# A mixture-of-experts tail under one condition on a count of choices, with the output stored one stage earlier

## The diff under test

`attend_top` stores `out` from `h`, a quarter for each sequence once its residual is added, and then the class tokens. Behind the last search it counts, over all tokens, the choices below 8: three operations of DVE, a matmul against ones, and a copy into `c.hits`. The stages `dispatch`, `run_selu_experts` and `gather_experts` become one stage, `last_experts`, in which each engine reads `c.hits` and does its part only where it is above zero. Inside that condition stand the former bodies; the buffers of dispatch and gather are laid into buffers of the expert stage, and `out` is stored a second time.

```diff
-def attend_top(c, tag, w_in, w_out, gate, idx, weight):
+def attend_top(c, tag, w_in, w_out, gate, idx, weight, out):
...
         @block.sync
...
+            for b in range(B):
+                sp.wait_ge(h_ok, 1 + NQ * (b + 1))
+                sp.dma_start(out[b, 1:, :].rearrange("(n p) d -> p n d", p=P),
+                             c.h[:, b * NQ:b * NQ + NQ, :]).then_inc(out_sent, 16)
+            sp.dma_start(out[:, 0, :], c.h[0:B, NT, :]).then_inc(out_sent, 16)
+            sp.wait_ge(out_sent, 16 * (B + 1))
...
         @block.tensor
...
+            pe.wait_ge(l_out, STEPS)
+            pe.wait_ge(hit_ok, 1)
+            pe.matmul(ps_x[:, 0:1], c.ones_bf[:, :], hit_bf[:, :], start=True, stop=True).then_inc(hit_mm, 1)
...
             dve.wait_ge(at_ok, STEPS)
+            dve.tensor_copy(idx[:, :, :], top_at[:, :, 0:2]).then_inc(kept, 1)
+            dve.wait_ge(kept, 1)
+            dve.scalar_tensor_tensor(out=hit[:, :, :], in0=idx[:, :, :], scalar=float(E),
+                                     in1=c.valid[:, :].rearrange("p (n a) -> p n a", a=1).broadcast_to([P, NT + 1, 2]),
+                                     op0=ALU.is_lt, op1=ALU.mult).then_inc(kept, 1)
+            dve.wait_ge(kept, 2)
+            dve.tensor_reduce(hit_rows[:, :], hit[:, :, :].rearrange("p n k -> p (n k)"), AX_X, ALU.add).then_inc(kept, 1)
+            dve.wait_ge(kept, 3)
+            dve.tensor_copy(hit_bf[:, :], hit_rows[:, :]).then_inc(hit_ok, 1)
             dve.tensor_tensor(sums[:, :], top[:, :, 0], top[:, :, 1], ALU.add).then_inc(kept, 1)
-            dve.tensor_copy(idx[:, :, :], top_at[:, :, 0:2]).then_inc(kept, 1)
...
+            dve.wait_ge(hit_mm, 1)
+            dve.tensor_copy(c.hits[:, :], ps_x[:, 0:1]).then_inc(kept, 1)
...
-def run_selu_experts(c, tag, w_in_dram, b_in_dram, w_out_dram, b_out_dram):
+def last_experts(c, tag, xn, idx, weight, w_in_dram, b_in_dram, w_out_dram, b_out_dram, out):
...
+        def found(eng):
+            return eng.value_load(c.hits[0:1, 0:1], min_val=0, max_val=2 * P * n_all)
+
         def used_tiles(eng):
+            eng.wait_ge(row_ok, 3)
             return eng.value_load(c.used[0:1, 0:1], min_val=0, max_val=TILES)
...
-            used = used_tiles(dve)
-            with dve.If(used > 0):
+            hits = found(dve)
+            with dve.If(hits > 0):
...
-def gather_experts(c, tag, weight, out):
...
-        dispatch(c, "last", c.ctx, idx)
-        run_selu_experts(c, "last", a["exp_wi"], a["exp_bi"], a["exp_wo"], a["exp_bo"])
-        gather_experts(c, "last", weight, out)
+        last_experts(c, "last", c.ctx, idx, weight, a["exp_wi"], a["exp_bi"], a["exp_wo"], a["exp_bo"], out)
```

More of the change, by code:

```diff
@@ L845, in attend_top @@
         sums = c.sbuf(st, "gate_sums", [P, NT + 1], F32)
+        hit = c.sbuf(st, "gate_hit", [P, NT + 1, 2], F32)
+        hit_rows = c.sbuf(st, "gate_hit_rows", [P, 1], F32)
+        hit_bf = c.sbuf(st, "gate_hit_bf", [P, 1], BF16)
         ps = c.psum(st, f"{tag}_ps_s", [P, 4 * S])
@@ L902, in attend_top @@
         kept = c.sem(st, "gate_kept")
+        hit_ok = c.sem(st, "gate_hit_ok")
+        hit_mm = c.sem(st, "gate_hit_mm")
+        out_sent = c.sem(st, "gate_out_sent")
         xt_mm = c.sem(st, f"{tag}_next_xt_mm")
@@ L1654, in _ @@
             dve.wait_ge(at_ok, STEPS)
+            dve.tensor_copy(idx[:, :, :], top_at[:, :, 0:2]).then_inc(kept, 1)
[7 more added lines that the diff above has]
+            dve.tensor_copy(hit_bf[:, :], hit_rows[:, :]).then_inc(hit_ok, 1)
             dve.tensor_tensor(sums[:, :], top[:, :, 0], top[:, :, 1], ALU.add).then_inc(kept, 1)
-            dve.tensor_copy(idx[:, :, :], top_at[:, :, 0:2]).then_inc(kept, 1)
-            dve.wait_ge(kept, 2)
+            dve.wait_ge(kept, 4)
             dve.reciprocal(sums[:, :], sums[:, :]).then_inc(kept, 1)
-            dve.wait_ge(kept, 3)
+            dve.wait_ge(kept, 5)
             dve.tensor_tensor(weight[:, :, :].rearrange("p k n -> p n k"), top[:, :, 0:2],
@@ L2153, in _ @@
                     slot(TILES // 2 - 1, k, k == 0)
-def run_selu_experts(c, tag, w_in_dram, b_in_dram, w_out_dram, b_out_dram):
+def last_experts(c, tag, xn, idx, weight, w_in_dram, b_in_dram, w_out_dram, b_out_dram, out):
     nc = c.nc
     HC = HIDDEN // P
+    n_all = NT + 1
+    groups = [range(b * NQ, b * NQ + NQ) for b in range(B)] + [range(NT, n_all)]
     with c.stage() as st:
+        both = c.sbuf(st, f"{tag}_both", [P, n_all, E], BF16)
+        both_ok = c.sem(st, f"{tag}_both_ok")
+        rank_mm = c.sem(st, f"{tag}_rank_mm")
+        chain = c.sem(st, f"{tag}_d_chain")
+        row_ok = c.sem(st, f"{tag}_row_ok")
+        sent = c.sem(st, f"{tag}_sent")
         w1 = c.sbuf(st, f"{tag}_w1", [P, DC, E, HIDDEN], F32)
@@ L2197, in run_selu_experts @@
         y_sent = [c.sem(st, f"{tag}_y_sent{i}") for i in range(2)]
-        block = st.enter_context(nc.Block())
+        got = w1[:, :, :, :].rearrange("p c e n -> p (c e n)")[:, 0:2 * n_all * D].rearrange(
+            "p (k n d) -> p k n d", k=2, d=D)
+        ys_ready = c.sem(st, f"{tag}_ys_ready")
+        clear = c.sem(st, f"{tag}_clear")
+        got_in = [c.sem(st, f"{tag}_got_in{i}") for i in range(len(groups))]
+        added = c.sem(st, f"{tag}_added")
+        out_sent = c.sem(st, f"{tag}_out_sent")
+        block = st.enter_context(nc.Block())
+        spare = grown[:, :, :].rearrange("p a s -> p (a s)")
+        more = low[:, :, :].rearrange("p a s -> p (a s)")
+        R = n_all * E
+        chosen = spare[:, 0:2 * R].rearrange("p (k n e) -> p k n e", k=2, e=E)
+        mine = spare[:, 2 * R:4 * R].rearrange("p (k n e) -> p k n e", k=2, e=E)
+        slot = spare[:, 4 * R:5 * R].rearrange("p (n e) -> p n e", e=E)
+        slot_in = spare[:, 5 * R:6 * R].rearrange("p (n e) -> p n e", e=E)
+        over = spare[:, 6 * R:7 * R].rearrange("p (e n) -> p e n", e=E)
+        base = more[:, 0:R + E].rearrange("p (n e) -> p n e", e=E)
+        past = more[:, R + E:R + E + TILES * (E - 1)].rearrange("p (t e) -> p t e", e=E - 1)
+        at = pre[:, 0, 0:2 * n_all].rearrange("p (k n) -> p k n", k=2)
+        has = pre[:, 1, 0:2 * n_all].rearrange("p (k n) -> p k n", k=2)
+        owner_f, tiles, begin = high[:, 0, 0:TILES], high[:, 1, 0:E], high[:, 1, E:2 * E + 1]
+        rank = ps_y[:, 0:n_all * E].rearrange("p (n e) -> p n e", e=E)
+        total = ps_x[:, 0:n_all * E].rearrange("p (n e) -> p n e", e=E)
         def parts(it, k, part, more):
             return it * 4 + (2 * k + part + more)
+        def found(eng):
+            return eng.value_load(c.hits[0:1, 0:1], min_val=0, max_val=2 * P * n_all)
         def used_tiles(eng):
+            eng.wait_ge(row_ok, 3)
             return eng.value_load(c.used[0:1, 0:1], min_val=0, max_val=TILES)
@@ L2211, in load_rows @@
                 sp.dma_start(rows[:, i % 2, :], c.xs[tag][i * P:(i + 1) * P, :]).then_inc(rows_in[i % 2], 16)
-            used = used_tiles(sp)
-            with sp.If(used > 0):
+            hits = found(sp)
+            with sp.If(hits > 0):
+                used = used_tiles(sp)
+                sp.wait_ge(sent, 16 * 2 * n_all)
                 for i in range(2):
@@ L2237, in _ @@
                     sp.wait_ge(y_sent[i], 16 + 16 * (TILES // 2))
+                sp.sem_inc(ys_ready, 1)
+                for b in range(B):
+                    sp.wait_ge(added, 2 * NQ * (b + 1))
+                    sp.dma_start(out[b, 1:, :].rearrange("(n p) d -> p n d", p=P),
+                                 c.h[:, b * NQ:b * NQ + NQ, :]).then_inc(out_sent, 16)
+                sp.wait_ge(added, 2 * n_all)
+                sp.dma_start(out[:, 0, :], c.h[0:B, NT, :]).then_inc(out_sent, 16)
+                sp.wait_ge(out_sent, 16 * (B + 1))
         @block.tensor
@@ L2288, in slot @@
                 second(it, k)
-            used = used_tiles(pe)
-            with pe.If(used > 0):
+            hits = found(pe)
+            with pe.If(hits > 0):
+                pe.wait_ge(both_ok, 1)
+                pe.matmul(ps_y[:, 0:n_all * E], c.before[:, :], both[:, :, :], start=True, stop=True
+                          ).then_inc(rank_mm, 1)
+                pe.matmul(ps_x[:, 0:n_all * E], c.ones_bf[:, :], both[:, :, :], start=True, stop=True
+                          ).then_inc(rank_mm, 1)
+                used = used_tiles(pe)
                 turn_rows(0, 0)
@@ L2333, in slot @@
                     rows_copy(it, k + 2)
-            used = used_tiles(act)
-            with act.If(used > 0):
+            hits = found(act)
+            with act.If(hits > 0):
+                used = used_tiles(act)
                 act.sem_inc(x_out, 1)
@@ L2352, in _ @@
         def _(pool):
-            used = used_tiles(pool)
-            with pool.If(used > 0):
+            hits = found(pool)
+            with pool.If(hits > 0):
+                used = used_tiles(pool)
+                pool.wait_ge(c.xs_clear, 16 * len(c.xs))
+                for n in range(n_all):
+                    for k in range(2):
```

(80 more changed lines are left out.)

## What the kernel has to compute

```python
def _L1_ffn_ref(x, gate_wi, gate_bi, gate_wo, gate_bo, exp_wi, exp_bi, exp_wo, exp_bo):
    ...                                                    # B, S, H, F, E, K = 2, 512, 256, 1024, 8, 2
    gate_logits = _ffn(xf, gate_wi, gate_bi, gate_wo, gate_bo)      # [n, 256]
    topv, topi = jax.lax.top_k(gate_logits, K)
    topv = topv / jnp.sum(topv, axis=-1, keepdims=True)
    onehot = (topi[..., None] == jnp.arange(E)).astype(x.dtype)     # only choices below E = 8 name an expert
    w = jnp.einsum('nk,nke->ne', topv, onehot)
    h = jax.nn.selu(jnp.einsum('nh,ehf->enf', xf, exp_wi) + exp_bi[:, None, :])
    out_e = jnp.einsum('enf,efh->enh', h, exp_wo) + exp_bo[:, None, :]
    out = jnp.einsum('enh,ne->nh', out_e, w)
    return out.reshape(Bb, Ss, Hh)
...
h = h + _L1_attn_ref(_layernorm(h, axis=-1), ...)          # causal attention over the 32 largest scores of a row
h = h + _L1_ffn_ref(_layernorm(h, axis=-1), ...)
return h
```

## Where the time went without the edit

| | us |
|---|---|
| median of three runs | 2102.57 |
| lowest and highest run | 2101.28, 2108.72 |
| span of the profiled execution | 2124.1 |
| PE busy in the span | 1465.5 |
| DVE busy in the span | 1461.2 |
| ACT busy, POOL busy in the span | 841.3, 583.8 |

### Profiler output for the unedited kernel

One profiled execution on the slowest core, in us unless ns is written; L12 is line 12 of the kernel. 1 busy time (PEld: TensorE's weight loads), 2 busy tenths in 40 slices (PEclk: granted clock), 3 DMA queues, 4 the chain that ended last, 5 costly groups with the idle time before them and its releaser, 6 DMA issues. The chain is left out here.

```text
span 2124.1 us, 35185 instructions
## 1 busy us (share of the span) xinstructions
PE 1465.5 (69%) x10388; PEld 865.2 (41%) x10421; DVE 1461.2 (69%) x4760; ACT 841.3 (40%) x2077; POOL 583.8 (27%) x1040
## 2 busy tenths in 40 slices
PE   6488897958888622999931677666667676777551
PEld 3123234524444421666610344444445444555440
DVE  3578885647777620111137899989989999998835
ACT  2166664215555400222212444445445544554330
POOL 4100000320000024000060445445454555555420
PEclk9699999978999956999965557767777777766765
DMA  5572220352321601111143102100020003000001
GB/s 161 171 258 78 70 79 8 102 153 77 74 74 38 245 28 65 45 45 46 42 149 97 47 19 51 51 7 9 26 73 26 9 26 89 11 1 1 1 1 41
DMA packets 87488, 137.65 MB, mean 65 GB/s; under 512 B 9720, under 2 KB 68000, under 8 KB 85540
## 3 DMA queue, kind: packets, MB, share of 16 engines
q1 hardware_dynamic: 84068, 127.38, 20.2%
q0 software_dynamic: 3264, 8.41, 1.2%
HBM read 82.50 MB, written 53.76 MB: 64 GB/s over the span
## 5 line engine op out<-in xcount | busy, mean ns | idle before, releaser
L1571 DVE MATCH_REPLACE8 top_left<-top_next,top_left 128x65 f32<-128x65 f32 (+15 forms) x768 | 322.5, 428 | 0.0
L1566 DVE MAX8 top_next<-top_left 128x8 f32<-128x65 f32 (+15 forms) x768 | 301.1, 433 | 0.0
L1479 POOL TENSOR_TENSOR top_e<-top_e,top_left 128x129 f32<-128x129 f32 (+15 forms) x256 | 191.3, 769 | 207.4 <-DVE top_left L1571 207.4
L1296 ACT ACTIVATE top_e<-top_ps_s,top_neg_max 128x129 f32<-128x129 f32 (+15 forms) x256 | 125.2, 489 | 242.3 <-POOL top_neg_max L1464 227.7
L667 DVE TENSOR_REDUCE tok_rowmax<-tok_ps_s 128x1 f32<-128x512 f32 x256 | 167.1, 688 | 45.2 <-PE tok_ps_s L509 42.5
L2127 DVE TENSOR_TENSOR moe_hid<-moe_act_gate,moe_ps_h 128x512 f32<-128x512 f32 x39 | 26.8, 688 | 220.3 <-ACT moe_act_gate L2088 220.3
L1142 PE MATMUL top_ps_pt<-ident,top_e 128*128 128x128 f32 x640 | 144.2, 356 | 34.5 <-issue 30.4
L667 DVE TENSOR_REDUCE rot_rowmax<-rot_ps_s 128x1 f32<-128x128 f32 (+3 forms) x256 | 115.7, 487 | 48.3 <-PE rot_ps_s L512 44.5
L640 ACT ACTIVATE tok_et<-tok_ps_st 128x1024 f32<-128x1024 f32 x128 | 124.4, 1021 | 53.2 <-PE tok_ps_st L543 53.1
L2027 PE MATMUL moe_ps_h<-moe_w,moe_rows_t 128*128 x312 | 141.7, 597 | 0.2 <-issue 0.2
L1308 ACT ACTIVATE top_prob_t<-top_ps_pt 128x128 f32<-128x128 f32 (+3 forms) x256 | 104.5, 431 | 73.6 <-PE top_ps_pt L1142 72.7
(11 more groups left out here) (363 smaller groups left out, 3172.5 us busy)
## 6 DMA issues: line engine op xcount, KB each, us to landing
moe_w<-in_moe_w SPq DMA_DIRECT2D x3, 4096.0 KB
moe_xs<-zeros SPq DMA_DIRECT2D x1, 5120.0 KB, 20.5
last_xs<-zeros SPq DMA_DIRECT2D x1, 5120.0 KB, 33.5
moe_rows<-moe_xs SPq DMA_DIRECT2D x40, 128.0 KB
moe_ys<-moe_y SPq DMA_DIRECT2D x38, 128.0 KB
v_rows<-tok_va SPq DMA_DIRECT2D x4, 1024.0 KB
tok_vs<-v_rows SPq DMA_DIRECT2D x16, 256.0 KB
v_rows<-rot_va SPq DMA_DIRECT2D x4, 1024.0 KB
```

Source lines behind the costliest of these rows:

```text
L1296: act.activation(e[:, U % KEPT, 0:keys(U)], row(U), ACT.Exp, bias=neg_max[:, U % 4:U % 4 + 1]).then_inc(e_ok, 1)
L1479: pool.tensor_tensor(e[:, U % KEPT, 0:w], e[:, U % KEPT, 0:w], left[:, U % 4, 0:w], ALU.subtract).then_inc(prob_ok, 1)
L1566: dve.max(next8[:, U % 2, step // 2, :], left[:, U % 4, 0:keys(U)]).then_inc(pick, 1)
L1571: ins = dve.match_replace(left[:, U % 4, 0:w], next8[:, U % 2, step // 2 - 1, :], left[:, U % 4, 0:w], 0.0)
```

## Timing with the edit

Faster: a run takes 1.5% less time than it did.

| | before | after |
|---|---|---|
| median, us | 2105.64 (4 runs, 2101.28 to 2113.42) | 2075.62 (4 runs, 2070.60 to 2076.88) |
| ratio, with 95% interval | | 0.9849 (0.9824 to 0.9874) |
| span of the profiled execution, us | 2124.1 | 2068.9 |

The kernel became 1.5% faster. The spans must not be subtracted: they are 55 us apart and the medians 30 us.

The account below looks back on a forecast made before the run. The prediction took the kernel, where the change acts, as one serial chain with nothing beside it. Removing 41.1 us and adding 5.7 gives 35 us, so 2102.57 becomes 2067.5 us, range 2061 to 2075.

Parts of the forecast that it names:

- That the condition would be false: At the new last stage: no choice is below 8, since only 8.42 us idle shows the experts' layers were skipped.
- Gather and store, 21.0 us: From 2103.11 to the end: clearing, 34 additions of zeros and the stores leave the chain, 21.0 us.
- The store is hidden once it is early: In the top attention: the store needs no more time, as the last residual is added 23 us before the chain's end.
- The count, about 1.5 us: Added behind the last search: three small DVE operations, the turn to PE and a copy, about 1.5 us, partly under the weights.
- Two stages' ends and conditions took 8.42 us, so one costs about 4.2 us: Behind dispatch: 8.42 us of stage changes, register loads and branches go; one stage's condition, about 4.2 us, is added.
- Dispatch, 11.7 us: After the top attention: dispatch's own chain, 2083.01 to 2094.69, leaves the serial chain, 11.7 us.
- The rival that the rebuilt attention runs at a lower granted clock: Matmuls between 1600 and 2050 at 0.60 take 52 us more, about 2119 us; slower by over 0.5%: chance 0.02.

## Review

### Why the prediction was right in the sum and wrong in the price of a stage

The main cause of the measured outcome is that the chain behind the top attention's last search became 34 to 35 us shorter. From the end of that search to the end of the span, called the tail here, it lasted 43.2 and 42.9 us in two traces of the kernel before, and 8.2 and 8.7 us in two of the kernel after. No other work ran beside it, so what was taken from it was taken from the time. The prediction forecast 35 us less; two comparisons gave ratios of 0.9849 (0.9824 to 0.9874) and 0.9840 (0.9816 to 0.9865), where the forecast was 2067.5 by 2102.57, 0.9833. Taken apart by kernels that each have a part of the change, ending at the same place:

| step | tail, us | taken away, us | forecast, us |
|---|---|---|---|
| kernel before | 42.9 | | |
| output stored in the attention; clearing, 34 additions and late store skipped | 23.5 | 19.4 | 21.0 |
| three stages made one, with the count ahead; dispatch still run | 16.4 | 7.1 | 8.42 - 4.2 - 1.5 = 2.7 |
| dispatch under the condition too | 8.2 | 8.2 | 11.7 |

In the third row, 8.42 us is the idle time behind dispatch in the kernel before, of which the prediction kept half, 4.2 us, for the stage that remains, and 1.5 us is its price of the count. The parts were taken away in this one order, and what the last two are worth depends on the order, as dispatch shows below. Against the second trace of the kernel after, whose tail is 8.7 us, the last step is 7.7 us.

- **That the condition would be false** (no choice below 8): right. No instruction of dispatch, the experts or the gather stands in the trace after.
- **Gather and store, 21.0 us**: right but for 1.6 us; the last stage then had register loads and branches on three engines, which is the likely reason and was not tried by itself. With the store alone put back behind the condition of the merged stage, the tail grew by 8.1 us, so the store by itself is there less than half of that term.
- **The store is hidden once it is early**: right. The last quarter was issued at 2038.07, 22 us before the last search ended.
- **The count, about 1.5 us**: too much. From the end of the search to the end of the count it is 1.56 us, but the weights that were computed there before took 0.87 us (2080.92 to 2081.79), so it adds 0.7 us.
- **"Two stages' ends and conditions took 8.42 us, so one costs about 4.2 us"**: this step failed. A stage with a condition has no fixed price. Two further stages with one instruction under their condition took 3.0 to 3.5 us together, 1.5 to 1.8 us each. The one long stage that remains takes 6.7 us from the count to the end; 1.2 us of it is the change of stages, which the prediction had left standing beside its term, so that 5.5 us stand in the place of 4.2. The likely cause is the jump over the experts' body, which was in the 8.42 us once and stays: in the 6.7 us there is no busy instruction, and the DMA queues carry eight packets, all of instructions; six ran in the 8.0 us between dispatch and the gather in the kernel before, and the two short stages needed none. The end of the stage and of the program is not what is long: with dispatch's chain put back into the same stage, 1.9 us follow it.
- **Dispatch, 11.7 us**: its length was right, but it is not a price that holds in every kernel. Before the change it stood alone, with one instruction packet beside it. Put back ahead of the condition of the merged stage, its chain again took 11.7 us, and the tail grew by 8.2 us only: seven instruction loads ran beside it, and 1.9 us followed it, where 6.7 us follow the count in the kernel after. About 3.5 us of what else follows the count had passed beside the chain. In a kernel of three stages dispatch alone was not taken away, so its price there was not measured.

The sum held because it was read from the outer ends of one unbroken chain; only what is left standing could be mispriced. By the prediction that was the weights' 0.87 us, the change of stages with 1.22 us, 1.5 us for the count and 4.2 us for the stage, 7.8 us; measured were 8.2 and 8.7 us. The count was put 0.8 us too high and the stage 1.3 us too low. That these two errors partly cancel is luck, and small beside 35 us.

The Trainium skill, Runtime: NRT & Kernel Launch, section Instruction fetch mechanics, says that a taken branch to a target outside the loaded window has to wait for a DMA fetch of instructions. The trace agrees: eight instruction packets in the 6.7 us behind the branch over the long body, none behind the branches over a short one. Which engine waited for which packet no run here shows.

The measured 2075.62 us stands 8 us above the forecast of 2067.5 us and 0.6 us above the upper end of the stated range; the measured ratio, applied to the 2102.57 us on which the forecast was built, gives 2070.8 us, inside it. Three of the 8 us are the base: three runs of before gave a median of 2102.57, the fourth moved it to 2105.64, and later sets of runs of that kernel gave 2106.24, 2109.48 and 2110.0. The other five are within the scatter of the stages ahead of the tail: the last search ended anywhere from 2059.3 to 2067.8 us in the six traces after the first two, which are of both kernels and of kernels with a part of the change. The span of 2124.1 us, from which every term was read, was an execution with an 18 us hold-up in an untouched stage; this did no harm, because the terms were differences inside the tail.

The rival that the rebuilt attention runs at a lower granted clock did not come: from 1600 to 2000 us the mean granted clock was 0.71 and 0.70 in the two traces before and 0.71 and 0.70 in the two after; over the whole span it was 0.789 and 0.791 before, 0.801 and 0.795 after.

### What to carry to other kernels

Work at the end of a program that stands alone is worth its full length, here 35 us, so a result that is already final should be stored when it becomes final, and a test for "nothing to do" should stand ahead of everything that prepares for doing it. Price such a chain by its outer ends; the price of one link depends on what else happens beside it, as with dispatch, 11.7 us long and worth 8.2 us. Before two spans are compared, look for the first instruction at which they part: here 18 us of 55 lay in a stage that no line of the change touches.

### What was not expected of the hardware

- A stage whose long body is skipped costs time without any busy instruction: 6.7 us from the count to the end of the program, with two bursts of instruction loads (0.08 MB), against 1.5 to 1.8 us for a whole stage with a short body.
- Part of that time can pass beside work of another engine: with 11.7 us of DVE operations put ahead of DVE's condition, 1.9 us followed them, and the kernel's end moved by 8.2 us and not by 11.7.
- Two executions of one kernel, neither of them at a notably lower clock (0.789 and 0.791), differed by 18 us in one stage of indirect gathers and matmuls, with equal busy times of DVE (51.1 us) and of ACT (14.1 us). The cause of the hold-up is open.
